# The last gated output before the next layer's first norm: reordering the seam between a Mamba layer and a linear layer

## The chip, the cores and the metric

The kernel runs on one core of one Trainium2 chip. The metric is the device time of one execution in microseconds (us), as the median of several executions. Engines are called PE (TensorE), DVE (VectorE), ACT (ScalarE), POOL (GpSimd) and SP (SyncE, which here only issues DMAs).

## What is computed

A small language-model tower on 2 x 1024 tokens with width 256, all in float32 outside the quantised MLP. Cut to what matters here:

```python
h = tok_embedding(x)                               # words and a spectrum of the ids
h = h + mamba_both_ways(layernorm(h))              # res + forward + backward scan
h = h + linear(layernorm(h))                       # 256 x 256, with a low-rank part in the weight
h = h + attention(layernorm(h))                    # causal, rotary
h = h + quantised_mlp(layernorm(h))

# of one direction of mamba:
y = scan(...) + u * D                              # 512 channels
y = y * silu(z)                                    # the gate
out = y @ out_w.T                                  # 512 -> 256
```

The place of the change is the seam between the second line and the third: the last piece of the Mamba output is gated, transposed, multiplied by `out_w` and added to the residual, and the linear layer's first group of 512 tokens is normalised and transposed.

## The kernel before

The Mamba layer works through 8 chunks of 512 tokens (two sequences, two directions, two halves). In each chunk 32 units (16 states by 2 pairs of channel blocks) go through POOL (`drive`: the input times B), ACT (`decays`: the exponentials), DVE (`scan`, and `weigh`: times C) and PE (`reduce_state`, line 755: eight transposing matmuls that sum the states into PSUM banks 0 and 1). When a pair of channel blocks is summed, DVE multiplies it by the gate (`take_y`, line 1519, which writes into `zT`), PE transposes it (`transpose_gated`, line 722, four transposes for each of four channel blocks), ACT copies the transposes from PSUM to `dtu` (`copy_gated`, line 1159), and PE multiplies by `out_w` (`out_project`, line 731, two halves of 256 tokens). DVE adds each half to `resid` (`add_out`, line 1525). For all chunks but the last this work of chunk c is spread over the first units of chunk c + 1. For the last chunk it stands by itself, and there it is mixed with the start of the linear layer.

The linear layer and what follows (the tail) work in rounds of 512 tokens. Round r begins with a norm: DVE's `tail_normalise(r)` (four BN_STATS, line 1580; four BN_AGGR, line 1583; then, behind ACT's square root `tail_deviation(r)`, line 1291, a reciprocal, line 1585, and four TENSOR_SCALAR, line 1591, into the single buffer `norm4`), PE's `transpose_norm(r)` (eight transposes, line 905, into banks 0 and 1), ACT's `copy_norm(r)` (two copies to `xT`, line 1298). Then PE's `token_major` (line 913) forms the linear layer's product, in two halves, with the transposes of the next round between them, and DVE adds it to `resid` (line 1626). POOL adds the bias of a round (line 598) as soon as that round's norm is written.

Each engine runs its instructions in the order in which they are written, and waits are semaphores. Round 0 reads tokens 0 to 511, whose Mamba outputs were added long before; so `tail_normalise(0)` needs nothing of the last chunk. `transpose_norm(0)` writes banks 0 and 1, where the last y is summed, and so has to wait until DVE has read that y. The order at the seam before:

```python
# PE                                      # ACT                          # DVE
transpose_gated(last, 0..1)               tail_deviation(0)              tail_normalise(0)
transpose_norm(0)                         copy_gated(last, 0..1)         take_y(last, 1)
transpose_gated(last, 2..3)               copy_norm(0)                   tail_normalise(1)
out_project(last, 0); (last, 1)           copy_gated(last, 2..3)         add_out(last, 0..1)
token_major of round 0, first half        tail_deviation(1)              the add of round 0
```

`tail_normalise(1)` waits for `transpose_norm(0)`, since both use `norm4`. ACT needs its square-root table for `tail_deviation`; the scans before it use the table of exp, and the compiler places an ACT_TABLE_LOAD ahead of the first instruction that needs another table. A copy needs none.

Of the kernel before, what the change touches and what calls it, by code (L numbers as in the profile page):

```python
# [60 lines left out]
NCH = len(CHUNKS)  # L61
TB = CHUNK // P
PAIRS = MI // 2
# [17 lines left out]
def slot_of(c):  # L81
    return c % 2
# [6 lines left out]
def unit(c, i):  # L89
    return UNITS * c + i  # L90
# [25 lines left out]
def tower(nc, x, out):  # L116
    g = x.__getitem__
    ctx = ExitStack()
    with ctx:
# [3 lines left out]
        def sem(name):  # L123
            return ctx.enter_context(nc.semaphore(name))
# [175 lines left out]
        y_gated = sem("y_gated")  # L300
# [50 lines left out]
        def chunk_start(c):  # L351
            b, _, h = CHUNKS[c]
            return b * SEQ + h * CHUNK

        def padded_start(c):
            b, _, h = CHUNKS[c]
            return b * PADDED + PAD + h * CHUNK
# [20 lines left out]
        def xt_users(eng, r):  # L378
            kind, g = ROUNDS[r]
            if kind == "lin":  # L380
                eng.wait_ge(lin_done, 2 * (g + 1))
            elif kind == "qkv":
                eng.wait_ge(v_done, 2 * (g + 1))
            else:
                eng.wait_ge(hid_done, MH * (g + 1))

        def attns_before(r):
            at_ = PLAN.index(ROUNDS[r])
            return QT * sum(1 for s in PLAN[:at_] if s[0] == "attn")
# [226 lines left out]
        def _(pe):  # L616
# [102 lines left out]
            def transpose_gated(c, m, dst):  # L719
                pe.wait_ge(y_gated, PAIRS * c + m // 2 + 1)  # L720
                for t in range(TB):
                    mm = pe.transpose(dst[:, t * P:(t + 1) * P], zT[slot_of(c)][:, t, m * P:(m + 1) * P], ident[:, :])
                mm.then_inc(gt_transposed, 1)

            def out_project(c, half, dst):
                d = CHUNKS[c][1]
                pe.wait_ge(gt_copied, MI * (c + 1))
                for t in range(2):
                    tb = 2 * half + t
                    for m in range(MI):  # L730
                        mm = pe.matmul(dst[:, t * DM:(t + 1) * DM], dtu_s[slot_of(c)][:, m, tb * P:(tb + 1) * P],  # L731
                                       out_w[:, d, m, :], start=(m == 0), stop=(m == MI - 1))
                mm.then_inc(out_projected, 1)
# [164 lines left out]
            def transpose_norm(r):  # L898
                pe.wait_ge(tail_norm, 4 * (r + 1))
                if r > 0:  # L900
                    pe.wait_ge(xt_copied, 2 * r)
                pe.wait_ge(probs_ready, attns_before(r))
                for k in range(KD):
                    for t in range(4):
                        mm = pe.transpose(bank[k][:, t * P:(t + 1) * P], norm4[:, t, k * P:(k + 1) * P], ident[:, :])
                    mm.then_inc(xt_transposed, 1)
# [48 lines left out]
            pe.wait_ge(lin_w_ready, 1)  # L955
            transpose_gated(last, 0, SIDE_A)
            transpose_gated(last, 1, SIDE_B)
            pe.wait_ge(y_gated, PAIRS * NCH)
            transpose_norm(0)
            pe.wait_ge(gt_copied, MI * last + 1)  # L960
            transpose_gated(last, 2, SIDE_A)
            pe.wait_ge(gt_copied, MI * last + 2)
            transpose_gated(last, 3, SIDE_B)
            out_project(last, 0, SIDE_A)
            out_project(last, 1, SIDE_B)
            r = 0
            for kind, g_ in PLAN:
# [66 lines left out]
        def _(act):  # L1034
# [122 lines left out]
            def copy_gated(c, m, src):  # L1157
                act.wait_ge(gt_transposed, MI * c + m + 1)
                act.copy(dtu_s[slot_of(c)][:, m, :], src).then_inc(gt_copied, 1)  # L1159
# [129 lines left out]
            def tail_deviation(r):  # L1289
                act.wait_ge(tail_stats, 8 * (r + 1))  # L1290
                act.activation(std4[:, :], meanvar4[:, :, 1], ACT.Sqrt, bias=eps[:, 0:1]).then_inc(tail_std, 1)

            def copy_norm(r):
                if r >= 2:
                    xt_users(act, r - 2)
                for k in range(KD):
                    act.wait_ge(xt_transposed, 2 * r + k + 1)
                    act.copy(xT[:, r % 2, k, :], bank[k]).then_inc(xt_copied, 1)  # L1298
# [22 lines left out]
                             bank[4 + past % 2][:, 0:m * P].rearrange("p (t q) -> p t q", t=m)).then_inc(probs_copied, 1)  # L1321

            last = NCH - 1
            tail_deviation(0)
            copy_gated(last, 0, SIDE_A)
            copy_gated(last, 1, SIDE_B)
            copy_norm(0)
            copy_gated(last, 2, SIDE_A)
            copy_gated(last, 3, SIDE_B)
            tail_deviation(1)  # L1330
            r = 0
            for kind, g_ in PLAN:
# [39 lines left out]
        def _(dve):  # L1372
# [141 lines left out]
            def take_y(c, pair):  # L1514

                dve.wait_ge(reduced, unit(c, NST * (pair + 1)))
                dve.wait_ge(z_ready, TB * (c + 1))
                gate = zT[slot_of(c)][:, :, pair * DM:(pair + 1) * DM]
                dve.tensor_tensor(gate, psum[:, 0:2, :].rearrange("p b (t d) -> p (b t) d", t=2), gate,
                                  ALU.mult).then_inc(y_gated, 1)  # L1520
# [51 lines left out]
            def tail_normalise(r):  # L1572

                kind, g_ = ROUNDS[r]
                if kind == "qkv":
                    dve.wait_ge(lin_added, 2 * (g_ + 1))
                if kind == "mlp":
                    dve.wait_ge(attn_added, 4 * (g_ + 1))
                for t in range(4):
                    dve.bn_stats(stats4[:, t, :], resid[:, 4 * g_ + t, :]).then_inc(tail_stats, 1)  # L1580
                for t in range(4):
                    dve.wait_ge(tail_stats, 8 * r + t + 1)
                    dve.bn_aggr(meanvar4[:, t, :], stats4[:, t, :]).then_inc(tail_stats, 1)
                dve.wait_ge(tail_std, r + 1)
                dve.reciprocal(rstd4[:, :], std4[:, :]).then_inc(tail_rstd, 1)
                dve.wait_ge(tail_rstd, r + 1)
                if r > 0:

                    dve.wait_ge(xt_transposed, 2 * r)
                for t in range(4):  # L1590
                    dve.tensor_scalar(norm4[:, t, :], resid[:, 4 * g_ + t, :], meanvar4[:, t, 0:1],
                                      rstd4[:, t:t + 1], ALU.subtract, ALU.mult).then_inc(tail_norm, 1)

            def peaks(a):
# [9 lines left out]
                if a >= 2:  # L1604
                    dve.wait_ge(probs_ready, a - 1)
                dve.tensor_scalar(neg_peak[:, a % 2:a % 2 + 1], peak[:, a % 2:a % 2 + 1], -SCALE, None,
                                  ALU.mult).then_inc(scores_step, 1)

            tail_normalise(0)
            take_y(NCH - 1, 1)  # L1610
            tail_normalise(1)
            add_out(NCH - 1, 0, SIDE_A)
            add_out(NCH - 1, 1, SIDE_B)
# [151 lines left out]
```

## Time and profile before

| | us |
|---|---|
| median of 3 executions | 1209.28 (1207.53 to 1210.13) |
| profiled execution, its own time | 1207.18 |
| its span | 1205.4 |
| PE busy | 998.9 (83%) |
| DVE busy | 986.4 (82%) |
| POOL busy | 892.1 (74%) |
| ACT busy | 637.0 (53%) |

The span runs from the first to the last instruction of the profiled execution, and its own time lies 1.78 us above it. The profiled execution is 2.10 us below the median of the three. The seam is at 960 to 978 us of the span; what follows it, to 1205 us, is the tail. In the rows below the first column is the start in us from the start of the span.

### The profile page before, as it was taken

The page shows a single profiled execution, that of the slowest core. Times are in us where ns is not written, and L with a number is a line of the kernel's source. Part 1 is how long each engine was busy: PE and PEld are TensorE (multiplying, and loading weights), DVE is VectorE, ACT ScalarE, POOL GpSimd, SP SyncE. Part 2 cuts the span into 40 slices and gives each one's busy share as a digit, 9 for nine tenths or more (in the row PEclk, how much of TensorE's full clock was granted, in tenths as well). Part 3 has the DMA queues.
Part 4 walks back from the last instruction along what each step waited for, and adds up shares of the span by engine and source line. Part 5 has one row for each costly group of instructions (what it writes and reads, how often), then busy time and mean ns, then how long its engine had stood idle before and what let it go on. Part 6 is the DMA issues. An engine that isn't in the chain of part 4 may idle for free.

```text
span 1205.4 us, 13190 instructions
## 1 busy us (share of the span) xinstructions
PE 998.9 (83%) x4436; PEld 674.9 (56%) x4436; DVE 986.4 (82%) x1114; ACT 637.0 (53%) x1049; POOL 892.1 (74%) x418
## 2 busy tenths in 40 slices
PE   6869977986997699879968986997755688999998
PEld 5345556544755565565546554754554574656554
DVE  4888999899989989998999899989999975454131
ACT  2876764466557546655764566557534321323432
POOL 4489899899969998998899889969999743020000
PEclk7879878987997799689878987996786799999999
DMA  8244444444434444454444445434595200000011
GB/s 247 62 133 144 147 151 155 148 142 162 156 112 166 158 154 149 136 173 140 143 155 157 143 147 164 159 119 150 175 299 170 78 1 0 1 1 1 1 35 35
DMA packets 85951, 149.82 MB, mean 124 GB/s; under 512 B 12001, under 2 KB 17975, under 8 KB 85529
## 3 DMA queue, kind: packets, MB, share of 16 engines
q1 hardware_dynamic: 84796, 147.23, 37.8%
q10 hardware_dynamic: 1088, 1.75, 0.6%
q8 instruction: 35, 0.57, 0.2%
q14 instruction: 32, 0.26, 0.1%
HBM read 146.33 MB, written 2.62 MB: 124 GB/s over the span
## 4 chain that ended last, share of the span: by engine, by line
PE 50%; DVE 24%; issue 10%; ACT 9%; POOL 4%; DMA 3%; SPq 0%; POOLq 0%; DVEq 0%; ACTq 0%
PE psum L686 16%; DVE psum L1504 12%; PE psum L755 10%; PE psum L1024 5%; PE psum L731 4%; DVE state L1504 4%; DVE state L1511 4%; PE psum L950 3%; PE psum L926 2%; ACT psum L1178 2%; PE psum L999 2%; PE psum L913 2%; DMA b_bc<-bc_scratch 2%; POOL state L560 2%; PE psum L694 2%
## 5 line engine op out<-in xcount | busy, mean ns | idle before, releaser
L560 POOL TENSOR_TENSOR state<-dtu,b_bc 128x1024 f32<-128x1024 f32 x256 | 596.5, 2358 | 18.3 <-PE psum L755 11.8
L755 PE MATMUL psum<-ident,state 128*128 128x128 f32 x2048 | 326.4, 321 | 165.5 <-DVE state L1511 151.8
L755 PEld LDWEIGHTS psum<-ident,state 128*128 128x128 f32 x2048 | 287.7, 167 | 260.8 <-DVE state L1511 136.0
L1178 ACT ACTIVATE psum<-dt,a_neg 128x512 f32<-128x512 f32 x512 | 332.4, 682 | 177.0 <-DVE state L1511 134.8
L571 POOL TENSOR_TENSOR state<-state,c_bc 128x1024 f32<-128x1024 f32 x88 | 207.4, 2356 | 50.3 <-issue 23.9
L1504 DVE TENSOR_TENSOR_SCAN psum<-psum,state 128x512 f32<-128x512 f32 x168 | 195.8, 1211 | 21.7 <-ACT psum L1178 20.3
L1504 DVE TENSOR_TENSOR_SCAN psum<-psum,carry,state 128x512 f32<-128x512 f32 x168 | 205.9, 1272 | 8.8 <-ACT psum L1178 8.7
L1511 DVE TENSOR_TENSOR state<-psum,c_bc 128x1024 f32<-128x1024 f32 x168 | 205.6, 1224 | 5.3
L686 PE MATMUL psum<-normT,fold_w 128*128 128x512 f32 x448 | 201.4, 592 | 0.0
L686 PEld LDWEIGHTS psum<-normT,fold_w 128*128 128x128 f32 x448 | 80.5, 190 | 81.1 <-issue 81.1
L1504 DVE TENSOR_TENSOR_SCAN state<-psum,carry,state 128x512 f32<-128x512 f32 x88 | 107.8, 1267 | 4.7 <-ACT psum L1178 4.7
L1504 DVE TENSOR_TENSOR_SCAN state<-psum,state 128x512 f32<-128x512 f32 x88 | 102.4, 1205 | 0.9 <-POOL state L560 0.9
L694 PE MATMUL psum<-z_w,normT 128*128 128x512 f32 x128 | 72.1, 696 | 0.0
L731 PE MATMUL psum<-out_w,dtu 128*128 128x256 f32 x256 | 58.6, 382 | 5.6 <-ACT dtu L1159 5.6
L1174 ACT COPY carry<-psum 128x2 f32<-128x2 f32 x84 | 13.1, 156 | 89.0 <-DVE state L1511 88.9
L610 POOL TENSOR_TENSOR qT<-rope 128x512 f32<-128x512 f32 x4 | 5.1, 1267 | 72.3 <-DVE rope L1638 72.3
L1024 PE MATMUL psum<-xT,w 128*128 128x512 f32 x128 | 55.7, 593 | 0.8 <-ACT xT L1298 0.8
L731 PEld LDWEIGHTS psum<-out_w,dtu 128*128 128x128 f32 x256 | 47.4, 190 | 13.5 <-ACT dtu L1159 7.7
L1661 DVE TENSOR_TENSOR mlp_q<-psum,b_q 128x512 f16<-128x512 f32 x8 | 5.5, 692 | 52.8 <-PE psum L913 52.8
L715 PE MATMUL psum<-low,row_w 49*128 49x512 f32 x64 | 45.4, 846 | 2.4 <-DVE dt L1489 1.6
L1130 ACT ACT_TABLE_LOAD x32 | 41.1, 1283 | 0.6
L1024 PEld LDWEIGHTS psum<-xT,w 128*128 128x128 f32 x128 | 24.0, 190 | 29.8 <-issue 28.2
(136 smaller groups left out, 1085.2 us busy)
## 6 DMA issues: line engine op xcount, KB each, us to landing
b_bc<-bc_scratch SPq DMA_DIRECT2D x256, 256.0 KB, 3.7
c_bc<-bc_scratch SPq DMA_DIRECT2D x256, 256.0 KB, 3.7
w<-in_w SPq DMA_DIRECT2D x2, 1024.0 KB, 8.5
out<-resid SPq DMA_DIRECT2D x8, 256.0 KB, 2.1
conv_bc<-in_f_conv_w SPq DMA_DIRECT2D x1, 1024.0 KB, 10.7
conv_bc<-in_b_conv_w SPq DMA_DIRECT2D x1, 1024.0 KB, 8.4
proj_w<-in_proj_w ACTq DMA_DIRECT2D x1, 654.5 KB, 6.3
ids<-in_ids SPq DMA_DIRECT2D x1, 512.0 KB, 8.4
```

Of the source, the lines that this page charges most:

```text
L560: pool.tensor_tensor(state[:, n % RING, :, :], dtu_s[slot_of(c)][:, 2 * pair:2 * pair + 2, :], b_bc[:, r, :].unsqueeze(1).to_broadcast([P, ...
L571: pool.tensor_tensor(h, h, c_bc[:, r, :].unsqueeze(1).to_broadcast([P, 2, CHUNK]), ALU.mult).then_inc(pool_weighed, 1)
L686: mm = pe.matmul(dst, fold_w[:, d, k, tap, m * P:(m + 1) * P], normT[:, k, off:off + CHUNK], start=(tap == 0 and k == 0), stop=(tap == TAP ...
L694: mm = pe.matmul(dst, normT[:, k, off:off + P], z_w[:, d, k, :], start=(k == 0), stop=(k == KD - 1))
L715: mm = pe.matmul(dst, row_w[0:LOW + 1, d, m * P:(m + 1) * P], low[0:LOW + 1, :], start=True, stop=True)
L731: mm = pe.matmul(dst[:, t * DM:(t + 1) * DM], dtu_s[slot_of(c)][:, m, tb * P:(tb + 1) * P], out_w[:, d, m, :], start=(m == 0), stop=(m == ...
L755: mm = pe.matmul(y_block(t, m2), state[:, n % RING, m2, t * P:(t + 1) * P], ident[:, :], is_transpose=True, start=(opens and t % 2 == 0 an ...
L1024: mm = pe.matmul(bank[2 + n % 4], w1[:, k, m * P:(m + 1) * P], x_[:, k, :], start=(k == 0), stop=(k == KD - 1))
L1130: act.preload_act_table_set("natural_log_exp_and_others")
L1178: act.activation(banks[:, m2, :], dt_s[slot_of(c)][:, m, :], ACT.Exp, scale=a_neg[:, d, q, m:m + 1]).then_inc(decay_ready, 1)
L1504: dve.tensor_tensor_scan(to, a, h, start, ALU.mult, ALU.add).then_inc(scanned, 1)
L1511: dve.tensor_tensor(state[:, n % RING, :, :], slot_banks(n), c_bc[:, r, :].unsqueeze(1).to_broadcast([P, 2, CHUNK]), ALU.mult).then_inc(we ...
```

## The change

In the seam DVE takes the last y first and does the first norm of the linear layer behind it. PE transposes all four channel blocks of the last y, multiplies the first half of the outputs, and only then transposes the norm of round 0; the second half of the outputs follows. ACT copies the four gated transposes first, and its square root and copies for round 0 come behind them. PE's separate wait for the gated y ahead of `transpose_norm(0)` goes, since the products ahead of it wait for that already.

```diff
@@ -955,13 +955,12 @@
             pe.wait_ge(lin_w_ready, 1)
             transpose_gated(last, 0, SIDE_A)
             transpose_gated(last, 1, SIDE_B)
-            pe.wait_ge(y_gated, PAIRS * NCH)
-            transpose_norm(0)
             pe.wait_ge(gt_copied, MI * last + 1)
             transpose_gated(last, 2, SIDE_A)
             pe.wait_ge(gt_copied, MI * last + 2)
             transpose_gated(last, 3, SIDE_B)
             out_project(last, 0, SIDE_A)
+            transpose_norm(0)
             out_project(last, 1, SIDE_B)
             r = 0
             for kind, g_ in PLAN:
@@ -1321,12 +1320,12 @@
                              bank[4 + past % 2][:, 0:m * P].rearrange("p (t q) -> p t q", t=m)).then_inc(probs_copied, 1)
 
             last = NCH - 1
-            tail_deviation(0)
             copy_gated(last, 0, SIDE_A)
             copy_gated(last, 1, SIDE_B)
-            copy_norm(0)
             copy_gated(last, 2, SIDE_A)
             copy_gated(last, 3, SIDE_B)
+            tail_deviation(0)
+            copy_norm(0)
             tail_deviation(1)
             r = 0
             for kind, g_ in PLAN:
@@ -1606,8 +1605,8 @@
                 dve.tensor_scalar(neg_peak[:, a % 2:a % 2 + 1], peak[:, a % 2:a % 2 + 1], -SCALE, None,
                                   ALU.mult).then_inc(scores_step, 1)
 
+            take_y(NCH - 1, 1)
             tail_normalise(0)
-            take_y(NCH - 1, 1)
             tail_normalise(1)
             add_out(NCH - 1, 0, SIDE_A)
             add_out(NCH - 1, 1, SIDE_B)
```

On DVE, at the end of the last chunk, before (`zT` is the gate and the gated y, `norm` is `norm4`, `std` and `rstd` are those of the tail's norms):

```order
 L1511 TENSOR_TENSOR state<-psum,c_bc 128x1024 [waits c_loaded3,scanned]
 L1580 BN_STATS stats<-resid 128x6 x4
 L1583 BN_AGGR meanvar<-stats 128x2 [waits tail_stats] x4
 L1585 RECIPROCAL rstd<-std 128x4 [waits tail_std]
 L1591 TENSOR_SCALAR norm<-resid,meanvar,rstd 128x256 [waits tail_rstd]
 L1591 TENSOR_SCALAR norm<-resid,meanvar,rstd 128x256 x3
 L1519 TENSOR_TENSOR zT<-psum,zT 128x4x256 [waits z_ready,reduced]
```

And in the changed kernel, whose lines are one lower here:

```order
 L1510 TENSOR_TENSOR state<-psum,c_bc 128x1024 [waits c_loaded3,scanned]
 L1518 TENSOR_TENSOR zT<-psum,zT 128x4x256 [waits z_ready,reduced]
 L1579 BN_STATS stats<-resid 128x6 x4
 L1582 BN_AGGR meanvar<-stats 128x2 [waits tail_stats] x4
 L1584 RECIPROCAL rstd<-std 128x4 [waits tail_std]
```

The gating of the last y stood behind the whole first norm; it now comes directly behind the last weighing, and the norm's instructions follow it unchanged.

On PE, at the same place, a piece of the difference (- is the kernel before, + the changed one):

```order
-L905 MATMUL psum<-ident,norm 128x128 [waits probs_ready,tail_norm,y_gated]
+L722 MATMUL psum<-ident,zT 128x128 [waits y_gated,gt_copied]
+L722 MATMUL psum<-ident,zT 128x128 x3
+L722 MATMUL psum<-ident,zT 128x128 [waits y_gated,gt_copied]
+L722 MATMUL psum<-ident,zT 128x128 x3
+L731 MATMUL psum<-out_w,dtu 128x256 [waits gt_copied]
+L731 MATMUL psum<-out_w,dtu 128x256 x7
+L905 MATMUL psum<-ident,norm 128x128 [waits probs_ready,tail_norm]
```

The eight transposes of the norm (L905) moved behind eight transposes of y and the eight matmuls of the first half of the outputs; the other eight matmuls follow them.

On ACT, at the same place, before (`dtu` takes the transposes of the gated y, `xT` those of the norm):

```order
 L1291 ACT_TABLE_LOAD
 L1291 ACTIVATE std<-meanvar,eps 128x4 [waits tail_stats]
 L1159 COPY dtu<-psum 128x512 [waits gt_transposed] x2
 L1298 COPY xT<-psum 128x512 [waits xt_transposed] x2
 L1159 COPY dtu<-psum 128x512 [waits gt_transposed] x2
 L1291 ACTIVATE std<-meanvar,eps 128x4 [waits tail_stats]
```

And in the changed kernel:

```order
 L1177 ACTIVATE psum<-dt,a_neg 128x512
 L1158 COPY dtu<-psum 128x512 [waits gt_transposed] x4
 L1290 ACT_TABLE_LOAD
 L1290 ACTIVATE std<-meanvar,eps 128x4 [waits tail_stats]
 L1297 COPY xT<-psum 128x512 [waits xt_transposed] x2
 L1290 ACTIVATE std<-meanvar,eps 128x4 [waits tail_stats]
```

The table load stood directly behind the last ACTIVATE of the scans, and the first square root ahead of all copies. It now stands behind the four copies of the gated y.

## Rows read from the trace of the kernel before

**Rows 1.** The chain that ended last, from the last weighing on: start, us, what.
```profile
960.41 1.23 DVE state L1511
961.64 1.31 DVE stats L1580 x4
...
964.13 1.05 DVE norm L1591 x3
965.18 1.15 DVE zT L1519
...
966.38 0.67 PE psum L905 x4
...
967.07 1.07 ACT xT L1298 x2
968.14 0.99 ACT dtu L1159 x2
...
969.18 7.17 PE psum L731 x32
976.35 1.74 PE psum L913 x8
...
978.17 0.69 DVE resid L1626
```

**Rows 2.** Timeline of PE from 961.4 us: start, us, engine line op.
```profile
961.10 1.68 PE L755 MATMUL psum<-ident,state 128*128 128x128 f32 x10
962.62 1.04 PE L722 MATMUL psum<-ident,zT 128*128 128x128 f32 x8
```

**Rows 3.** Timeline of all engines around the seam.
```profile
963.26 0.30 ACT L1291 ACTIVATE std<-meanvar,eps 128x4 f32<-128x4 f32 x1 [6.25 <-DVE meanvar L1583]
963.47 1.05 ACT L1159 COPY dtu<-psum 128x512 f32<-128x512 f32 x2
965.10 1.22 DVE L1519 TENSOR_TENSOR zT<-psum,zT 128x1024 f32<-128x1024 f32 x1
967.31 1.04 PE L722 MATMUL psum<-ident,zT 128*128 128x128 f32 x8
968.03 1.09 ACT L1159 COPY dtu<-psum 128x512 f32<-128x512 f32 x2
968.98 0.33 ACT L1291 ACTIVATE std<-meanvar,eps 128x4 f32<-128x4 f32 x1
```

**Rows 4.** Chain of waits later in the tail: the slot of a norm's transposes.
```profile
1142.37 0.87 PE psum L905 x8
```

**Rows 5.** Timeline of ACT from 1055 us: copies, a table load, a square root.
```profile
1063.24 1.07 ACT L1298 COPY xT<-psum 128x512 f32<-128x512 f32 x2 [4.37 <-PE psum L905]
1064.33 1.28 ACT L1291 ACT_TABLE_LOAD   x1
1065.63 0.30 ACT L1291 ACTIVATE std<-meanvar,eps 128x4 f32<-128x4 f32 x1
```

**Rows 6.** PE in stretches of 0.5 or 2 us: length, busy (count), PEclk, DMA share, GB/s.
```profile
954.50:955.00 0.50, 0.50 (x5) 0.88 0.00 0
955.00:955.50 0.50, 0.50 (x4) 0.50 0.00 0
...
961.00:961.50 0.50, 0.50 (x4) 0.50 0.00 0
961.50:962.00 0.50, 0.50 (x5) 0.79 0.00 0
...
964.00:966.00 2.00, 0.00 (x0) 1.00 0.00 0
...
998.00:1000.00 2.00, 1.23 (x2) 0.81 0.00 0
1000.00:1002.00 2.00, 2.00 (x4) 0.50 0.00 0
1002.00:1004.00 2.00, 2.00 (x6) 0.83 0.00 0
```

**Rows 7.** Timeline of PE: a reduction of eight in chunk 6, at a low clock.
```profile
839.73 1.97 PE L755 MATMUL psum<-ident,state 128*128 128x128 f32 x8 [2.07 <-DVE state L1511]
```

**Rows 8.** Timeline of PE: its two long waits in the seam and after the linear layer.
```profile
966.38 1.09 PE L905 MATMUL psum<-ident,norm 128*128 128x128 f32 x8 [2.72 <-DVE zT L1519]
...
998.77 1.57 PE L999 MATMUL psum<-xT,wq 128*128 128x512 f32 x2 [2.57 <-issue]
```

## The prediction

> **What bounds the kernel now.** I began with the chain that ended last, at the last weighing of the Mamba layer. Its pieces [rows 1] show that the first norm of the linear layer lies on the path: from 961.64 us DVE takes statistics and normalises, gates the last y only at 965.18, PE transposes the norm at 966.38, ACT copies it, then copies the last two blocks of y, and only at 969.18 do the output products begin. They take 7.17 us in one run, and the linear layer's first half follows at 976.35. All of round 0's norm is ahead of products that don't need it, while nothing needs the norm until those products are done. That is the reserve.
>
> The timelines say what each engine could have done. PE finished the last reduction at 961.10 + 1.68 = 962.78 and the first eight transposes of y by 963.66 [rows 2]; then it stood idle until 966.38. ACT had both copies done at 964.52 [rows 3]. So the last y, which DVE could have gated from 962.8 on, is what was missing.
>
> **The new seam, step by step**, at the durations of these rows.
>
> DVE: the last weighing ends at about 961.64 [rows 1]. The gating waits for the last reduction, 962.78, and starts at about 962.81 (ACT started 0.02 us after PE's end in [rows 1]; I take 0.03). DVE is idle meanwhile for 1.2 us, which costs nothing by itself. The gating takes 1.22 [rows 3] and ends at 964.03.
>
> PE: it started 0.06 us after the gating before (965.10 + 1.22 = 966.32, then 966.38), so the last eight transposes of y start at 964.09. The waits on ACT's first copies don't hold them: without the square root ahead of them those copies begin no later than before, and they ended at 964.52, ahead of the second four transposes at about 964.6. From the start of these eight to the first output product was 969.18 - 967.31 = 1.87 us [rows 1, 3], with two copies of ACT in it that weren't held up (ACT was free of the norm's copies at 968.14, when they could start anyway, to within 0.2 us). So the products start at **964.09 + 1.87 = 965.96 instead of 969.18: 3.22 us earlier.**
>
> The norm's eight transposes, which before stood in PE's idle time, now stand between the two halves. Their slot in a busy stream is 0.87 us [rows 4]. This is the one cost on the path: 3.22 - 0.87 = **2.35 us** earlier for the linear layer's first product, which starts at 974.00.
>
> **What must be ready by then**, since PE runs in order. The transposes of the norm are due at 965.96 + 7.17 / 2 = 969.54. DVE has the statistics done by 964.03 + 1.6 = 965.6. ACT, though, no longer has its table: the load stood in idle time, far ahead of the seam, and now stands behind the four copies of y, which end at 964.09 + 1.87 - 0.05 = 965.91. The nearest row is the same sequence later in the tail: copies until 1064.31, load at 1064.33 for 1.28, square root at 1065.63 for 0.30 [rows 5]. From the end of the copies to the end of the root are 1.62 us, so the root ends at 967.53. From there to the end of the norm were 965.18 - 963.56 = 1.62 us [rows 1, 3], so the norm ends at 969.15 and PE may start at 969.2: **0.34 us ahead of need.** The table load is hidden, but only just; each further 0.1 us beyond that goes on the path.
>
> The Trainium skill (ScalarE: Activation LUTs, What ACT_TABLE_LOAD costs) gives such a switch about 2.66 us, 1283 ns for the load and about 1380 ns for a drain. The load's length is what the rows have, 1.28 us; the drain is not in them, since the root follows the load by 0.02 us. By the page's total the norm would end near 970.5 and the gain would be about 1.4 instead of 2.35. The rows decide; it stands below as a rival.
>
> The copies of the norm follow at about 970.2 to 971.3, due at 974.00: cover 2.7 us. The second norm needs the first's transposes out of `norm4` and ACT's second root, which is behind those copies: root until 971.5, norm until 973.1; PE wants it after the linear layer's first half, at 974.00 + 1.74 = 975.74: cover 2.6 us. Behind it on DVE stand the two adds of the outputs and the add of round 0. The second output add must wait for the products at 974.00 and takes 0.7; DVE is free at 974.8, and the add of round 0 is due at 975.8 (978.17 before). POOL's bias starts with the norm, at 969.1 instead of 965.3, and its four adds end at 971.9; round 0's add needs two of them by 975.8. If they held up the start of the second norm for those 0.2 us, or by a whole add, its cover of 2.6 takes it. With these gone, what is late next is again the round of the linear layer, where DVE's norms set the pace; all of it shifts with the add of round 0, without changing length. SP's output DMAs wait for the very last adds and move with them.
>
> **The sum**: the profiled execution's 1207.18 - 2.35 = 1204.83. The median of the three is 2.10 us higher, and the same shift gives 1209.28 - 2.35 = 1206.93, my forecast. Bounds on the two unseen quantities: the gating's wait for PE is nothing more than counted if the clock is up, and at a low clock the last eight of the reduction and the eight transposes take up to 1.97 - 1.04 = 0.93 us more [rows 2, 7], so that the gain falls to about 1.4. Upwards the idle time of PE removed can save more than itself, by the clock, as the second rival says. A difference of 0.2%, 2.42 us here, is about what a measurement of this kernel can tell from none: the forecast lies just inside it.
>
> **Rivals.**
>
> *The clock rises too late.* The granted clock was 0.50 until 961.5 and rose at about 961.75 [rows 6], just in time for the last reduction. Before, PE waited for y until 966.38, so a low clock up to there cost nothing; now the gating hangs on that reduction. If the clock rises at 963.6 or later, the gain is 2.35 - 0.93 = 1.4: 1207.9. For it: the same eight matmuls at a low clock took 1.97 in chunk 6 [rows 7], and the rise need not come at the same instant in each execution. Against it: this trace had it in time.
>
> *The idle time costs clock too.* PE's wait of 2.57 us ahead of 998.77 [rows 8] was followed by a low clock: 0.81, 0.50 and 0.83 in three stretches of 2 us [rows 6], which by half of each missing share times two is 2 x (0.19 + 0.50 + 0.17) = 1.7 us of lost work. The wait of 2.72 us at the seam [rows 8], no shorter, kept 1.00. Executions in which it did not would gain 2.35 + 1.7 = 4.0; where about half do, the medians differ by about 3.2: 1206.1, and by 4.0 at most: 1205.3.
>
> *The norm comes late.* With a drain behind the table load, as above, PE stands 1 us between the two halves and the gain is 1.4: 1207.9. Against it are [rows 5].
>
> *The gain is taken back.* A wait that I placed off the path ends last: the root of the second norm stands behind the norm's copies on ACT, and three adds stand behind that norm on DVE. To take the whole gain it would have to be 2.6 + 2.35 = 5 us late, which no row suggests; or the shift meets a low clock that the kernel before had escaped, and 1.7 to 2.4 us go again: 1209.0. This would also be the picture if the change did not do what it says.
>
> *Slower.* The clock fell at about 954.9 and was low for some 6.8 us, while PE was busy in part of them [rows 6]. If in the changed kernel it stayed low through the seam and for as long again in the products, the last reduction and the last transposes of y would cost 0.93 us each, the products would start at 967.8, and 6.8 us of them at half speed would cost 3.4: 0.93 + 0.93 + 3.4 - 2.35 = 2.9 slower, 1212.2. The sign turns where the low clock lasts to about 968.8, 1 us into the products (1.86 + 0.5 = 2.35). For it: the products now start 3.2 us nearer to that low stretch. Against it: up to 963.66 PE does the same work in both kernels, and the clock had risen in it.
>
> **How the numbers follow.** Forecast 0.46, clock too late 0.22, clock saved 0.14, norm late 0.05, taken back 0.09, slower 0.04. The range of 1204.9 to 1209.2 leaves out the slower case, part of the one where nothing remains, and the outer part of the clock saved. Faster by over 0.2% is what of the forecast falls beyond 2.42 us (a little under half of 0.46) and most of the clock saved: 0.34. Slower is the last rival: 0.04. The rest is within 0.2%: 0.62.
>
> **What would show it.** In the trace after: the gating directly behind the last weighing and about 1.2 us idle ahead of it; the output products 4.3 us behind the last weighing (7.5 before); no idle time of PE between the halves, and the root ending 1.6 us after the last copy of y; the linear layer's first product 12.4 us behind the last weighing (14.7 before). Wrong would be: idle time of PE ahead of the norm's transposes (the norm late), more than 1.2 us ahead of the gating (the clock), the add of round 0 behind a wait for DVE itself (the gain given back), or a distance from that add to the end that is longer than the 227 us of before (978.17 to 1205.4).

## The result, and the profile after

The changed kernel took 1201.28 us in the median of 6 executions (1199.4 to 1204.82), the kernel before 1208.36 in the median of its 6. The ratio is 0.9944, with a 95% interval of 0.9929 to 0.996: faster, and by 7.1 us between the medians, three times the 2.35 us that were forecast. The profiled execution took 1201.80, its span 1200.0, against 1207.18 and 1205.4.

The chain that ended last, of the changed kernel, from the last weighing on (start, us, what). It answers to [rows 1]:

```profile
956.70 4.74 PE psum L755 x24
...
961.46 1.24 DVE zT L1518
...
962.84 0.64 PE psum L722 x4
963.50 1.08 ACT dtu L1158 x2
...
964.63 3.72 PE psum L731 x16
968.35 0.87 PE psum L905 x8
969.22 3.46 PE psum L731 x16
972.68 1.74 PE psum L913 x8
...
974.50 0.69 DVE resid L1625
```

The norm has left the path, all but its eight transposes, 0.87 us between the two halves of the products. The timeline of the same stretch shows what the prediction needed of ACT and DVE, and answers to [rows 3]:

```profile
959.05 1.23 DVE L1510 TENSOR_TENSOR state<-psum,c_bc 128x1024 f32<-128x1024 f32 x1
961.46 1.22 DVE L1518 TENSOR_TENSOR zT<-psum,zT 128x1024 f32<-128x1024 f32 x1 [1.19 <-PE psum L755]
963.50 1.07 ACT L1158 COPY dtu<-psum 128x512 f32<-128x512 f32 x2 [0.52 <-PE psum L722]
964.59 1.28 ACT L1290 ACT_TABLE_LOAD   x1
965.88 0.30 ACT L1290 ACTIVATE std<-meanvar,eps 128x4 f32<-128x4 f32 x1
966.43 1.38 DVE L1590 TENSOR_SCALAR norm<-resid,meanvar,rstd 128x256 f32<-128x256 f32 x4
970.34 1.52 DVE L1590 TENSOR_SCALAR norm<-resid,meanvar,rstd 128x256 f32<-128x256 f32 x4
```

The last weighing ends at 960.28, the products start 4.35 us later (7.54 before) and the first linear product 12.40 us later (14.71 before): 2.31 us gained at the seam, 2.35 forecast. The rest of the 5.4 us between the two spans lies at two other places. One is ahead of the seam, in code that both kernels share: the last weighing ended at 961.64 before and at 960.28 now, 1.36 us earlier, and the first gating of all, in the first chunk, was already 1.36 us earlier (127.89 against 129.25 us). The other is behind the linear layer. The chain before, at the query and key products and the round behind them:

```profile
996.20 2.57 issue
998.77 8.80 PE psum L999 x16
```

The same two pieces of the changed kernel:

```profile
992.54 2.56 issue
995.10 7.11 PE psum L998 x16
```

In this wait PE stands until DVE's last add of the linear layer is done (at 995.00 in the changed kernel). It is the same length, the products behind it are 1.69 us shorter. Where the kernel before had a granted clock of 0.81, 0.50 and 0.83 in three stretches of 2 us [rows 6], the changed one has full clock (length, busy, count, PEclk, DMA share, GB/s):

```profile
994.00:996.00 2.00, 0.90 (x2) 1.00 0.00 0
996.00:998.00 2.00, 2.00 (x6) 1.00 0.00 0
998.00:1000.00 2.00, 2.00 (x6) 1.00 0.00 0
```

1.36 + 2.31 + 1.69 = 5.36 of the 5.4 us. The experiments ask three things: is the 1.69 us chance or a consequence of the change; is the 1.36 us chance; and does the seam work as the prediction says.

### The profile page after: what moved, and what is told of

Same layout as the page of the kernel before. It is cut to its first block, busy times and chain, and to the rows that moved or that the text cites. A ratio compares the mean times of both kernels' runs of the same rounds, so it can differ in the third digit from the quotient of the medians.

```text
span 1200.0 us, 13190 instructions
## 1 busy us (share of the span) xinstructions
PE 995.4 (83%) x4436; PEld 673.0 (56%) x4436; DVE 986.4 (82%) x1114; ACT 637.2 (53%) x1049; POOL 892.2 (74%) x418
## 4 chain that ended last, share of the span: by engine, by line
PE 50%; DVE 25%; issue 11%; ACT 8%; DMA 3%; POOL 3%; SPq 0%; DVEq 0%; POOLq 0%; ACTq 0%
PE psum L686 16%; DVE psum L1503 13%; PE psum L755 10%; PE psum L1023 5%; DVE state L1503 4%; PE psum L731 4%; DVE state L1510 4%; PE psum L950 3%; PE psum L926 2%; ACT psum L1177 2%; PE psum L998 2%; PE psum L913 2%; PE psum L694 2%; DMA b_bc<-bc_scratch 2%; POOL state L560 1%
```

## The experiments

The most useful measure turned out to be the time in one profile from the end of the last weighing to the end of the span, since what lies ahead of it is common to all these kernels and varies by several us. I call it the tail time: 243.76 in the profile before, 239.72 in the changed one.

### Both kernels again

Unchanged, twice each, with times and a profile of each.

> The kernel before, unchanged, once more: a second profile of it and a measure of how far two sets of times of one kernel lie apart. Theory A (the change gave 2.3 us at the seam, and the rest of the 6.8 us is the clock in the stretch around 999 us and chance in the start-up): ratio 1.000 to within 0.002; the seam takes 14.7 us from the end of the last weighing to the first product of the linear layer. Rival B (a large part of the 6.8 us is chance between executions): the milestones ahead of the seam lie elsewhere by more than 1 us, and the ratio may be off 1.000 by 0.002 or more.

> The changed kernel, unchanged, once more. Theory A: 12.4 us from the last weighing to the first product of the linear layer, as in its first profile; ratio 0.995 to 0.997; the query and key products start without a fall of the clock in most executions. Rival B: the ratio comes nearer to 0.998, the 2.3 us of the seam alone.

> The changed kernel, unchanged, a third set of times. If only the part from the last weighing on differs (4.04 us by the profiles), ratio 0.9967, within 0.9955 to 0.998, and 239.7 us from the last weighing to the end. Rival (something ahead of the seam is faster too): 0.995 or less.

> The kernel before, unchanged, again: ratio 1.000 to within 0.002, 243.7 us from the last weighing to the end; the time up to the last weighing may differ by several us from its other profiles, as it does between these.

| kernel, set | median us | ratio to before, interval | last weighing ends | first linear product behind it | tail time | query and key, 16 matmuls |
|---|---|---|---|---|---|---|
| before, first profile | | | 961.64 | 14.71 | 243.76 | 8.80 |
| ctl_before | 1206.61 | 1.0 (0.9983 to 1.0017) | 959.80 | 14.7 | 243.70 | 8.80 |
| before_again | 1206.47 | 1.0009 (0.9989 to 1.0028) | 960.92 | 14.7 | 243.78 | 8.80 |
| changed, first profile | 1201.28 | 0.9944 (0.9929 to 0.996) | 960.28 | 12.40 | 239.72 | 7.11 |
| ctl_after | 1202.50 | 0.9977 (0.9959 to 0.9994) | 958.71 | 12.4 | 239.69 | 7.10 |
| after_again | 1202.08 | 0.9965 (0.9947 to 0.9983) | 962.99 | 12.4 | 239.71 | 7.10 |

The tail time is the same to 0.1 us in three profiles of each kernel, and 4.04 us apart in the first two (3.98 to 4.09 in any pair). The fall of the clock is there in all three of the kernel before and in none of the changed one. So the 1.69 us are no lottery. The ratio of ctl_after, 0.9977, missed its forecast of 0.995 to 0.997 and lies nearer to the 0.998 of its rival, the gain of the seam alone; its profile, with full clock and a tail time of 239.69, doesn't bear that rival out. The rival of ctl_before was half right: the last weighing ended 1.84 us earlier than in the first profile, while the ratio stayed at 1. What varies is the part ahead of the seam: the end of the last weighing lies between 958.1 and 965.7 us in all eighteen profiles of this study, the first gating of the first chunk already between 126.8 and 133.3, and the times of the kernel before in the last set reach from 1203.19 to 1213.15 over 33 executions. 4.04 us of 1207 are a ratio of 0.9967. It lies in the intervals of the second set and the third and just above that of the first, whose 6 executions of each kernel gave 0.9944 (0.9929 to 0.996). "Something ahead of the seam is faster too" is not borne out: the second and third set are what the tail alone gives.

### Is it the clock? Filling TensorE's waits

Into a wait of PE go 18 transposes of the identity into a free bank. They are extra work whose result nothing reads, and take 2.13 us. The runs fill_qkv_after, delay_8, delay_16, delay_21, dve_only, pe_act_only, table_early and norm_last were executed once each, so of these the tail times and the rows are compared, and not the whole times.

```diff
@@ kernel before, fill_seam_before
             transpose_gated(last, 1, SIDE_B)
+            for _ in range(18):
+                pe.transpose(bank[4][:, 0:P], ident[:, :], ident[:, :])
             pe.wait_ge(y_gated, PAIRS * NCH)
@@ kernel before, fill_qkv_before; changed kernel, fill_qkv_after
                     if g_ == 0:
+                        for _ in range(18):
+                            pe.transpose(bank[4][:, 0:P], ident[:, :], ident[:, :])
                         pe.wait_ge(lin_added, 8)
```

> The kernel before, with 18 transposes of the identity into a free bank in TensorE's wait for the last gated y (they are extra work whose result nothing reads). They take about 2.3 us of a wait of 2.7. Theory A, clock part at the seam (the wait costs the clock in some executions of the kernel before): 0.7 to 1.7 us faster than before, ratio 0.9986 to 0.9994. Rival (the clock is not lost in that wait): ratio 1.000, 14.7 us through the seam.

Tail time 243.66 against 243.7 to 243.8, first linear product at the same place as before, ratio 1.0016 (1.0001 to 1.0031): nothing gained. (That this ratio lies just above 1 I put down to what lies ahead of the seam, as the tail time is unchanged.) The rival holds. The wait of 2.72 us at the seam did not cost the kernel before its clock, in any of its three profiles either, and my rival for the seam falls.

> The kernel before, with 18 transposes of the identity into a free bank in TensorE's wait ahead of the query and key products (extra work that nothing reads). Theory A (that wait costs the clock, 1.7 us, in most executions of the kernel before): ratio 0.9986 to 0.999, and the first 16 matmuls of the query and key products take 7.1 us instead of 8.8. Rival (the clock falls there only now and then): ratio 1.000.

Tail time 242.01, 1.7 us less than before, and the fall of the clock is gone; ratio 0.9989 (0.9973 to 1.0006), where the forecast 0.9986 to 0.999 lies inside, though the interval takes in 1 as well. The stretch of the filled wait and the one behind it, where the kernel before had 0.50:

```profile
992.99:996.39 3.40, 2.84 (x21) 1.00 0.00 0
996.49:999.79 3.30, 3.30 (x9) 1.00 0.00 0
```

> The changed kernel with 18 transposes of the identity in TensorE's wait ahead of the query and key products (extra work that nothing reads). Clock theory: there is no fall of the clock to prevent, so 239.7 us from the last weighing to the end, unchanged, where the same edit of the kernel before gave 1.7. Rival (the filling helps by something else than the clock): 238.0.

Tail time 239.75 against 239.7: unchanged. The same edit gives 1.7 us to the one kernel and nothing to the other, so what it gives is the clock's, and the filling is worth nothing by itself.

### Why did the change keep the clock? Delaying it again

Transposes of the identity ahead of the first linear product (work that nothing reads) push everything behind the seam of the changed kernel back towards its old place.

```diff
@@ changed kernel, delay_8, delay_16, delay_21
             out_project(last, 1, SIDE_B)
+            for _ in range(8):        # 16, 21
+                pe.transpose(bank[4][:, 0:P], ident[:, :], ident[:, :])
             r = 0
```

> The changed kernel with 8 transposes of the identity into a free bank ahead of the first linear product (extra work that nothing reads), which delays it by 0.87 us. Clock theory (the clock's changes stand at fixed distances from the last weighing, and the kernel before lost 1.7 us because its wait ahead of the query and key products lay where one falls): 239.7 + 0.87 = 240.6 us from the last weighing to the end if this delay does not reach that place, 242.3 if it does. Rival (a delay is only a delay): 240.6.

> The same with 16 transposes, 1.74 us of delay. Clock theory: 241.4 us from the last weighing to the end without the fall of the clock, 243.1 with it; the fall should be there in at least one of the three delays. Rival: 241.4.

> The same with 21 transposes, 2.3 us of delay, which puts everything behind the seam back where it was in the kernel before. Clock theory: the clock falls 37.6 us behind the last weighing and the first 16 matmuls of the query and key products take 8.8 us instead of 7.1; 243.7 us from the last weighing to the end, 4.0 more than the changed kernel for 2.3 us of delay. Rival: 242.0.

| kernel | delay put in | query and key products start behind the last weighing | clock falls at | tail time |
|---|---|---|---|---|
| changed | 0 | 34.82 | not | 239.72 |
| delay_8 | 0.87 | 35.69 | not | 240.65 |
| delay_16 | 1.74 | 36.57 | 37.61 | 243.20 |
| delay_21 | 2.3 | 37.10 | 37.62 | 243.74 |
| before | | 37.13 | 37.62 | 243.76 |

This is a step, not a slope: the second 0.87 us of delay cost 2.55. And delay_21 gives back 4.02 of the change's 4.04 us for 2.3 us of delay. The chain of delay_16:

```profile
999.70 2.57 issue
1002.27 8.80 PE psum L1000 x16
```

and of delay_8:

```profile
993.47 2.57 issue
996.04 7.10 PE psum L1000 x16
```

The granted clock in stretches before and behind that place. Of delay_8, from 30.8 us behind the last weighing on:

```profile
991.15:994.55 3.40, 2.32 (x14) 1.00 0.00 0
994.55:997.95 3.40, 1.91 (x5) 1.00 0.00 0
998.05:1001.35 3.30, 3.30 (x9) 1.00 0.00 0
```

Of delay_16, in the same stretches:

```profile
996.50:999.90 3.40, 2.82 (x16) 1.00 0.00 0
999.90:1003.30 3.40, 1.03 (x3) 1.00 0.00 0
1003.40:1006.70 3.30, 3.30 (x5) 0.50 0.00 0
```

What is common to the profiles is where the clock can change. It rose 0.07 to 0.10 us behind the end of the last weighing in all eighteen profiles of the study, though that end came anywhere in 7.6 us, and in every one of the kernels above in which it fell near the query and key products it did so at 37.61 to 37.64 us behind it. Two kernels below fell at other places, which match changes of these: cast_later at 34.21, with the rise at 37.62, and dve_only at 41.06, where the kernel before rose at 41.03. So the places at which the clock can change are fixed relative to the work, whether it changes there depends on TensorE's work ahead of them, as the filling and the delays show, and a wait of the same 2.57 us costs 1.7 us or nothing by where it lies to them. The traces also show that the work gets into step on its way. From the clock's last rise to the first gating of a chunk were 48.7 to 51.5 us in the second chunk of the eighteen profiles, a spread of 2.8; the spread is 1.0 us in the third chunk, 0.3 in the fourth and fifth, 0.1 in the sixth and seventh, and 0.04 in the last. The chunks themselves take up the difference: from the first gating of the first chunk to that of the second were 110.0 to 113.6 us, from the seventh to the eighth 108.48 to 108.55. By which waits they do so, no run here tests.

### A test by another shift, and a faster version

In every profile so far DVE's last norm of the linear layer takes 2.8 us instead of 1.4. In the changed kernel (timeline):

```profile
982.11 1.38 DVE L1590 TENSOR_SCALAR norm<-resid,meanvar,rstd 128x256 f32<-128x256 f32 x4
...
986.64 1.90 POOL L604 CAST w_q<-w 128x2048 fp8e4<-128x2048 f32 x1
986.85 2.80 DVE L1590 TENSOR_SCALAR norm<-resid,meanvar,rstd 128x256 f32<-128x256 f32 x4
```

POOL casts the MLP's weight just then. The Trainium skill (SBUF — State Buffer, SBUF: two separate sides) has POOL and some kinds of DVE's instructions share one pair of ports, which one instruction holds to its end while the other engine is blocked; the row agrees, as the norm goes on when the cast ends, at 988.5. The weights are wanted only by the MLP, so the casts can go behind the second rotary round, where POOL idles through the attention.

```diff
@@ changed kernel, cast_later; cast_later_fill also has the 18 transposes of fill_qkv_after
-                if kind == "lin" and g_ == 3:
-
-                    pool.wait_ge(tail_late, 16 * LATE_LOADS)
-                    pool.tensor_copy(b2_q[:, :], b2[:, :]).then_inc(quantised, 1)
-                    pool.tensor_copy(w2_q[:, :, :], w2[:, :, :], saturate=False).then_inc(quantised, 1)
                 if kind == "qkv":
...
+                    if g_ == 1:
+                        pool.wait_ge(tail_late, 16 * LATE_LOADS)
+                        pool.tensor_copy(b2_q[:, :], b2[:, :]).then_inc(quantised, 1)
+                        pool.tensor_copy(w2_q[:, :, :], w2[:, :, :], saturate=False).then_inc(quantised, 1)
```

> The changed kernel with GpSimd's two casts of the MLP's weights moved from the linear layer's last round to behind the second rotary round. In the profiles VectorE's last norm of the linear layer takes 2.8 us instead of 1.4 while the cast of w2 runs. Without it the chain is 1.4 us shorter: 238.3 us from the last weighing to the end. The clock theory adds that the wait ahead of the query and key products moves to about 30.8 to 33.4 us behind the last weighing; if a fall of the clock lies there, it costs 1.7: 240.0. Rival (the cast does not hold VectorE up): 239.7.

> The same with 18 transposes of the identity in TensorE's wait ahead of the query and key products (extra work that nothing reads), which guard the clock. 238.3 us from the last weighing to the end whatever the clock does elsewhere, 1.4 less than the changed kernel; ratio to the kernel before 0.9955, within 0.994 to 0.997.

The norm takes 1.38 us in cast_later, and yet its tail time is 239.97, longer than the changed kernel's 239.72 and what the clock theory had for this case (240.0). The query and key products start at 33.40 us behind the last weighing, and the clock falls at 34.21 and comes back at 37.62: the stretch that follows the wait has 0.50.

```profile
994.33:997.73 3.40, 0.84 (x3) 1.00 0.00 0
997.73:1001.13 3.40, 3.40 (x5) 0.50 0.00 0
```

With the wait filled, the clock stays, and the tail time is 238.26, as forecast (238.3). A good edit of 1.4 us was worth less than nothing for where it put a wait. cast_later has 1204.89 us, ratio 0.9981 (0.9967 to 0.9994); cast_later_fill has 1200.29, ratio 0.9957 (0.994 to 0.9974), in the same set as after_again's 1202.08. The tail time says it is 1.45 us faster than the changed kernel; the times alone, with their spread of several us, would not show that.

### The parts of the seam

VectorE's part alone:

```diff
@@ kernel before, dve_only
-            tail_normalise(0)
             take_y(NCH - 1, 1)
+            tail_normalise(0)
             tail_normalise(1)
```

> The kernel before with VectorE's part of the change alone: it gates the last y first, the norm behind it; TensorE and ScalarE keep their order, so the norm's transposes still stand ahead of the last eight transposes of y. Seam theory: the products wait for the norm, which is now later: 0.5 to 1.5 us slower than before from the last weighing to the first linear product (15.1 to 16.1 us instead of 14.7). Rival (gating y early is worth something by itself): 14.7 or less.

It is worse than either theory had it: the products start 9.58 us behind the last weighing and the first linear product 18.79. The chain shows both reasons:

```profile
959.28 1.23 DVE zT L1519
960.52 3.64 issue
964.16 1.14 PE psum L905 x8
965.30 1.72 PE psum L722 x8
...
967.68 9.21 PE psum L731 x32
976.89 1.74 PE psum L913 x8
```

PE waits for the norm, which stands ahead of y's transposes in its order, 3.64 us of it on the chain, and then the clock falls 6.92 us behind the last weighing and is back at 13.75: the products take 9.21 us instead of 7.17, and from the norm's first transpose to the first product, most of it at the low clock, are 3.52 us instead of 2.80 [rows 1]. Without these 2.04 and 0.72 us the first linear product would be at 16.03, inside the forecast of 15.1 to 16.1. The sign was right, the size was not, and the clock is what I had left out. Tail time 247.70.

The parts of TensorE and ScalarE alone:

```diff
@@ changed kernel, pe_act_only
             last = NCH - 1
+            tail_deviation(0)
             copy_gated(last, 0, SIDE_A)
...
             copy_gated(last, 3, SIDE_B)
-            tail_deviation(0)
             copy_norm(0)
@@ VectorE
-            take_y(NCH - 1, 1)
             tail_normalise(0)
+            take_y(NCH - 1, 1)
             tail_normalise(1)
```

> The changed kernel with VectorE in the old order (the norm first) and ScalarE's square root ahead of the copies of y, which that order needs. Seam theory: y is gated at the old time, 4.7 us behind the last weighing, the products start at 6.6 to 6.7 instead of 7.5, and the norm's transposes between their halves take 0.87 back: 14.6 to 14.8 us to the first linear product, no gain. Rival (the order of TensorE is where the gain is): 13.5 or less.

The products start at 6.61, inside the forecast 6.6 to 6.7. But the first linear product comes at 16.35, not at 14.6 to 14.8:

```profile
969.84 5.41 PE psum L731 x16
975.25 0.87 PE psum L905 x8
976.12 3.46 PE psum L731 x16
979.58 1.74 PE psum L913 x8
```

The first half takes 5.41 us, against 3.72 in the changed kernel: the clock fell 6.91 us behind the last weighing and rose at 10.33, as the stretches on either side of its fall show:

```profile
966.80:970.10 3.30, 1.32 (x9) 1.00 0.02 5
970.20:973.50 3.30, 3.30 (x9) 0.50 0.00 0
```

Less these 1.69 us it is 14.66, as the seam theory has it. So here the wait at the seam, 2.80 us long, is followed by a low clock, where in the kernel before, with 2.72 us and arranged a little differently, it was not; that it is the wait that costs it was not tested by filling it. Its tail time is 243.67 because the query and key products then came late enough, at 38.77, to keep theirs. Neither half of the change is worth anything alone, by the tail times.

The table load:

```diff
@@ changed kernel, table_early
             last = NCH - 1
+            act.preload_act_table_set("sqrt_and_others")
             copy_gated(last, 0, SIDE_A)
```

> The changed kernel with the square-root table loaded ahead of the four copies of y, in ScalarE's idle time, as it was in the kernel before. Theory (the load is hidden, with 0.3 us of cover): the first square root ends 1.3 us earlier, the time from the last weighing to the first linear product stays at 12.4 us to within 0.1. Rival (the load is on the path): 0.3 us or more less.

The first square root ends 4.49 us behind the last weighing instead of 5.91; the first linear product and the tail time (239.72) are the same to 0.01 us: the load was hidden.

The place of the norm's transposes:

```diff
@@ changed kernel, norm_last
             out_project(last, 0, SIDE_A)
-            transpose_norm(0)
             out_project(last, 1, SIDE_B)
+            transpose_norm(0)
```

> The changed kernel with the norm's eight transposes behind both halves of the output products instead of between them. Seam theory: the products are unchanged, but TensorE then stands and waits for ScalarE's two copies, about 1.1 us, and the second norm, which needs the first one's buffer, is 3.6 us later than in the changed kernel, 1 us beyond its cover: the first linear product 13.4 to 13.6 us behind the last weighing instead of 12.4. Rival (the place of the transposes is indifferent): 12.4.

The first linear product comes at 13.12, 0.3 us ahead of the forecast, but DVE's add of it at 16.12 against 14.21. Its timeline:

```profile
975.31 1.04 PE L905 MATMUL psum<-ident,norm 128*128 128x128 f32 x8
975.95 1.07 ACT L1297 COPY xT<-psum 128x512 f32<-128x512 f32 x2 [6.09 <-PE psum L905]
977.07 1.99 PE L913 MATMUL psum<-lin_w,xT 128*128 128x256 f32 x8 [0.73 <-ACT xT L1297]
977.46 1.38 DVE L1590 TENSOR_SCALAR norm<-resid,meanvar,rstd 128x256 f32<-128x256 f32 x4
978.76 1.28 DVE L1524 TENSOR_TENSOR resid<-resid,psum 128x512 f32<-128x512 f32 x2
...
980.07 0.69 DVE L1625 TENSOR_TENSOR resid<-resid,psum 128x512 f32<-128x512 f32 x1
```

The second norm waits for the first one's buffer, three adds stand behind it on DVE, and the layer is 1.9 us late; the clock falls again at 37.62, and the tail time is 243.35. Between the halves is the right place.

## Why the prediction was wrong

**The seam was right, step by step.** The gating waited 1.19 us for the last reduction (1.2 forecast), the products started 4.35 us behind the last weighing (4.32), the norm's slot between the halves took 0.87 (0.87), the first linear product came at 12.40 (12.36). The gain there was 2.31 us, for 2.35.

**The covers held.** The table load, at 1.28 us and followed by the root after 0.01, ended the root 1.61 us behind the copies (1.62); the norm was ready at 967.81 and due at 968.35, 0.54 us ahead (0.34 forecast), and table_early shows that nothing hung on it. So there is no drain in these rows, and the total of 2.66 us that the Trainium skill gives for a switch (ScalarE: Activation LUTs, What ACT_TABLE_LOAD costs) would have been wrong here. The second norm had its cover: it ended at 971.86 for transposes at 974.24. It took 1.52 us instead of 1.38, which may be the end of POOL's bias adds beside it.

**The step that failed** is the sentence that what lies behind the seam "shifts with the add of round 0, without changing length". It changed: from that add to the end were 227.2 us before and 225.5 now. The wait ahead of the query and key products moved, relative to the clock's changes, from a place where it cost 1.7 us to one where it cost nothing. I had the price right, 1.7 us from [rows 6] (the length of the three stretches times the shares missing in them; the runs give 1.69), and the mechanism as a rival, but at the wrong wait (the one at the seam, which fill_seam_before shows to be harmless in the kernel before) and as a matter of chance with 0.14. That this rival's upper value, 4.0 us, is the size that came is luck. Had I put the term in the sum, it would have been 2.35 + 1.7 = 4.05; the profiles say 4.04. But that the wait would miss the fall at its new place, only 2.31 us earlier, the rows of the kernel before could not tell: delay_8 and delay_16 put the border only 0.87 to 1.74 us behind it.

**The range failed for a second reason.** The step above alone would have left the time inside it: 1209.28 - 4.04 = 1205.24, above the bound of 1204.9. But 1201.28 is 7.1 us below the median beside it, of which the kernels account for 4.04, and that median had itself come down by 0.9 with three more executions. The other 3 us I put down to chance in the part ahead of the seam, in 6 executions of each. That is inferred and not shown for these executions, of which one each has a profile: there that part gave 1.36 us, and the two later sets, with 0.9977 and 0.9965, did not have it. I had taken three executions, 2.6 us apart, for the spread of the kernel; 33 executions are 10 us apart.

**The rivals.** The clock did not rise too late, in any profile; the norm was not late; the gain was not taken back but added to; and the slower case, a low clock in the products, did not come, though dve_only and pe_act_only show that it can be had at this place by a slightly different order.

## What to carry to other kernels

An edit that moves work by 2 us also moves every later wait of TensorE relative to the changes of its clock, and one wait can be worth 1.7 us, as much as the edit. Read the granted clock behind each such wait (here of 2.57 us) before and after, and test with a filled wait and a few graded delays: here a step in place of a slope was the clock. Measure such small edits in the profile, from the last event that both kernels share to the end, where they agreed to 0.1 us while whole executions lay 10 us apart. And when the first of two independent chains is moved off the path, price its in-order followers (here a table load) by the nearest row of the same sequence.

## What the runs showed of the hardware that I had not expected

From the seam on the clock's changes kept their place relative to the work to 0.03 us, in eighteen profiles whose start-ups differed by 6.5 us, and the work came into step with them in the course of the eight chunks; I had taken them for chance. A wait of 2.56 or 2.57 us was followed by a fall of the clock in the kernel before, in fill_seam_before, delay_16, delay_21, norm_last and cast_later, by one 0.15 us before its end in dve_only, and by none in the changed kernel, in table_early, delay_8 and pe_act_only. And a cast on POOL of 1.90 us lengthened four small instructions of DVE on other data from 1.38 to 2.80 us.
